# Relation products on four groups of 32 rows, and another sequence for gates and layer norms, in a two-layer graph transformer

## The diff under test

The relation matrices of 2 heads stand as a block on 32 rows. A tile takes four key products and four value products of 256 columns; the two of the same 32 rows go into one PSUM bank, relation by relation. One semaphore says that all eight are there. ScalarE copies the first two banks and VectorE the other two, keys and values of four heads each; TensorE waits for both copies before the next tile. For the outputs, ScalarE computes silu in place of the sigmoid, and that frees the bank; VectorE mixes by one operation per tile with inputs that were weighted ahead (`residuals_weighted`, at the start of each edge stage), takes mean and variance by `bn_stats` and `bn_aggr`, and normalizes by one or two operations per tile. ScalarE's squares are gone.

```diff
-ROWS_PE = 64
+ROWS_PE = 32
...
-        def related_at(k):
-            return ps[:, 4 + 2 * k:6 + 2 * k, :].rearrange("p g (r d) -> p g r d", d=ROWS_PE)
+
+
+        def related_at(part):
+            return ps[:, 4 + 2 * part:6 + 2 * part, :].rearrange("p g (r d) -> p g r d", d=ROWS_PE)
+
+        def lines_at(j, part):
+            width = 2 * ROWS_PE
+            return (table_rows[j].rearrange("p r (k c) -> p (r k) c", k=2)[:, :, part * width:(part + 1) * width]
+                    .rearrange("p r (g d) -> p g r d", d=ROWS_PE))
...
-                    pe.wait_ge(s_yu, n)
+                    pe.wait_ge(s_ye, n)
...
-                    pe.wait_ge(s_yu, min(b + 2, NBATCH))
+                    pe.wait_ge(s_ye, min(b + 2, NBATCH))
...
-                for k, (ready, copied) in enumerate(((s_tk, s_tkc), (s_tv, s_tvc))):
-                    if n * BT + j > 0:
-                        pe.wait_ge(copied, n * BT + j)
-                    for group in range(P // ROWS_PE):
-                        rows = slice(group * ROWS_PE, (group + 1) * ROWS_PE)
-                        mm = pe.matmul(bank(4 + 2 * k + group, P, 0, RELS * ROWS_PE), kv_t[b % 2][rows, k, j * P:(j + 1) * P],
-                                       rel_mats[rows, k, :, :].rearrange("p r d -> p (r d)"), start=True, stop=True)
-                    mm.then_inc(ready, 1)
+                if n * BT + j > 0:
+                    pe.wait_ge(s_lca, n * BT + j)
+                    pe.wait_ge(s_lcd, n * BT + j)
+                for k in range(2):
+                    for pair in range(P // ROWS_PE):
+                        rows = slice(pair * ROWS_PE, (pair + 1) * ROWS_PE)
+                        at = bank(4 + pair, P, 0, 2 * RELS * ROWS_PE).rearrange("p (r k d) -> p r k d", k=2, d=ROWS_PE)[:, :, k, :]
+                        mm = pe.matmul(at, kv_t[b % 2][rows, k, j * P:(j + 1) * P], rel_mats[rows, k, :, :], start=True, stop=True)
+                mm.then_inc(s_lr, 1)
...
-                        pe.wait_ge(s_cen2, b - 1)
+                        pe.wait_ge(s_res, b - 1)
...
-            def keys(l, b, j):
+            def lines_copied(l, b, j):
                 n = l * NBATCH + b
-                act.wait_ge(s_tk, n * BT + j + 1)
+                act.wait_ge(s_lr, n * BT + j + 1)
                 if n > 0:
                     act.wait_ge(s_t_out[j], 16 * n)
-                act.activation(table_rows[j][:, :, 0:HID].rearrange("p r (g d) -> p g r d", d=ROWS_PE), related_at(0), copy).then_inc(s_tkc, 1)
+                act.activation(lines_at(j, 0), related_at(0), copy).then_inc(s_lca, 1)
...
-                act.activation(gate.rearrange("p t c -> p (t c)"), ps[:, 3, 0:BN], ACT.Sigmoid).then_inc(s_ye, 1)
-
-            def squared(l, b):
-                n = l * NBATCH + b
-                act.wait_ge(s_cen, n + 1)
-                act.activation(squares[0], mixed, ACT.Square).then_inc(s_sq, 1)
+                act.activation(gate.rearrange("p t c -> p (t c)"), ps[:, 3, 0:BN], ACT.Silu).then_inc(s_ye, 1)
 
             def rooted(l, b):
                 act.wait_ge(s_var, l * NBATCH + b + 1)
-                act.activation(stats[0][:, 3, :], stats[0][:, 2, :], ACT.Sqrt).then_inc(s_sd, 1)
+                act.activation(roots[0], moments[0][:, :, 1], ACT.Sqrt, bias=eps_col[:, 0:1]).then_inc(s_sd, 1)
...
-                dve.tensor_copy(table_rows[j][:, :, HID:LINE].rearrange("p r (g d) -> p g r d", d=ROWS_PE), related_at(1)).then_inc(s_tvc, 1)
+                dve.wait_ge(s_lr, n * BT + j + 1)
+                dve.tensor_copy(lines_at(j, 1), related_at(1)).then_inc(s_lcd, 1)
...
-            def per_tile(k, row):
-                return stats[k][:, row, :].unsqueeze(2).broadcast_to([P, BT, HID])
-
-            def centred(k, source, out_ap, done):
-                chained(dve.tensor_reduce(stats[k][:, 0, :], source, AX.X, ALU.add))
-                chained(dve.tensor_scalar(stats[k][:, 0, :], stats[k][:, 0, :], 1.0 / HID, None, ALU.mult))
-                dve.tensor_tensor(out_ap, source, per_tile(k, 0), ALU.subtract).then_inc(done, 1)
-
-            def variances(k, squared, n, done):
-                dve.wait_ge(squared, n + 1)
-                chained(dve.tensor_reduce(stats[k][:, 1, :], squares[k], AX.X, ALU.add))
-                dve.tensor_scalar(stats[k][:, 2, :], stats[k][:, 1, :], 1.0 / HID, EPS, ALU.mult, ALU.add).then_inc(done, 1)
-
-            def deviations(k, roots, n):
-                dve.wait_ge(roots, n + 1)
-                chained(dve.reciprocal(stats[k][:, 3, :], stats[k][:, 3, :]))
+            def measured(k, source, done):
+                for j in range(BT):
+                    own.step(dve.bn_stats(halves[k][:, j, :], source[:, j, :]))
+                own.wait()
+                for j in range(BT):
+                    ins = dve.bn_aggr(moments[k][:, j, :], halves[k][:, j, :])
+                ins.then_inc(done, 1)
+
+            def deviations(k, rooted, n):
+                dve.wait_ge(rooted, n + 1)
+                chained(dve.reciprocal(roots[k], roots[k]))
+
+            def residuals_weighted(l):
+                dve.wait_ge(s_et, NBATCH * (l + 1))
+                chained(dve.tensor_scalar(alpha_part[:, :], alpha[:, :], -1.0, 1.0, ALU.mult, ALU.add))
+                for b in range(NBATCH):
+                    tiles = slice(b * BT, (b + 1) * BT)
+                    own.step(dve.tensor_tensor(emb[:, tiles, :], emb[:, tiles, :], alpha_part[:, tiles].unsqueeze(2).broadcast_to([P, BT, HID]), ALU.mult))
 
...
-            def gated(l, b):
+            def mixes(l, b):
                 n = l * NBATCH + b
                 dve.wait_ge(s_ye, n + 1)
                 if n > 0:
                     dve.wait_ge(s_emb, n)
-                y_ps = ps[:, 3, 0:BN].rearrange("p (t c) -> p t c", t=BT)
-                dve.tensor_tensor(mixed, y_ps, gate, ALU.mult).then_inc(s_yu, 1)
-
-            def mixes(l, b):
-                n = l * NBATCH + b
-                rows_now = emb[:, b * BT:(b + 1) * BT, :]
+                for j in range(BT):
+                    t = b * BT + j
+                    ins = dve.scalar_tensor_tensor(out=mixed[:, j, :], in0=gate[:, j, :], scalar=alpha[:, t:t + 1], in1=emb[:, t, :], op0=ALU.mult, op1=ALU.add)
+                ins.then_inc(s_yu, 1)
                 dve.wait_ge(s_yu, n + 1)
-                chained(dve.tensor_tensor(mixed, mixed, rows_now, ALU.subtract))
-                chained(dve.tensor_tensor(mixed, mixed, alpha[:, b * BT:(b + 1) * BT].unsqueeze(2).broadcast_to([P, BT, HID]), ALU.mult))
-                chained(dve.tensor_tensor(mixed, mixed, rows_now, ALU.add))
-                centred(0, mixed, mixed, s_cen)
+                measured(0, mixed, s_var)
 
             def embeddings(l, b):
                 n = l * NBATCH + b
+                dve.wait_ge(s_var, n + 1)
+                for j in range(BT):
+                    own.step(dve.scalar_tensor_tensor(out=mixed[:, j, :], in0=mixed[:, j, :], scalar=moments[0][:, j, 0:1], in1=gain[:, :],
+                                                      op0=ALU.subtract, op1=ALU.mult))
                 deviations(0, s_sd, n)
-                chained(dve.tensor_tensor(mixed, mixed, per_tile(0, 3), ALU.mult))
-                chained(dve.tensor_tensor(mixed, mixed, gain[:, :].unsqueeze(1).broadcast_to([P, BT, HID]), ALU.mult))
-                dve.tensor_tensor(emb[:, b * BT:(b + 1) * BT, :], mixed, shift[:, :].unsqueeze(1).broadcast_to([P, BT, HID]), ALU.add).then_inc(s_emb, 1)
+                for j in range(BT):
+                    ins = dve.scalar_tensor_tensor(out=emb[:, b * BT + j, :], in0=mixed[:, j, :], scalar=roots[0][:, j:j + 1], in1=shift[:, :],
+                                                   op0=ALU.mult, op1=ALU.add)
+                ins.then_inc(s_emb, 1)
 
...
-                def heads_centred(b):
+                def heads_measured(b):
                     dve.wait_ge(s_hy, b + 1)
+                    measured(1, ps[:, 4 + b % 2, 0:BN].rearrange("p (t c) -> p t c", t=BT), s_var2)
+
+                def results(b):
                     if b > 1:
                         dve.wait_ge(s_out[b % 2], 16 * BT * (b // 2))
-                    centred(1, ps[:, 4 + b % 2, 0:BN].rearrange("p (t c) -> p t c", t=BT), result[b % 2], s_cen2)
-                    dve.wait_ge(s_cen2, b + 1)
-
-                def results(b):
+                    dve.wait_ge(s_var2, b + 1)
                     deviations(1, s_sd2, b)
-                    dve.tensor_tensor(result[b % 2], result[b % 2], per_tile(1, 3), ALU.mult).then_inc(s_res, 1)
+                    for j in range(BT):
+                        ins = dve.tensor_scalar(result[b % 2][:, j, :], ps[:, 4 + b % 2, j * HID:(j + 1) * HID], moments[1][:, j, 0:1], roots[1][:, j:j + 1],
+                                                ALU.subtract, ALU.mult)
+                    ins.then_inc(s_res, 1)
+
+                def currents(b):
+                    n = o * NBATCH + b
+                    dve.wait_ge(s_var, n + 1)
```

(104 more changed lines are left out.)

## The program it belongs to

```python
# 3125 nodes, 100000 edges sorted by dst, 8 node types, 8 relations, 8 heads of 16, 2 layers
def gt_layer(x, src, dst, ntype, etype, Wk, Wq, Wv, Wa, pri, Watt, Wmsg, skip, g, b):
    k = typed_linear(x, ntype, Wk).reshape(n, H, HS)      # weights by the node's type
    q = typed_linear(x, ntype, Wq).reshape(n, H, HS)
    v = typed_linear(x, ntype, Wv).reshape(n, H, HS)
    k_j, q_i, v_j = (k[src], q[dst], v[src])
    kw = rel_apply(k_j, etype, Watt)                      # 16x16 per head and relation
    a = (kw * q_i).sum(-1) * pri[:, etype].T / SQRT_D
    alpha = softmax of a over the edges with the same dst
    m = rel_apply(v_j, etype, Wmsg)
    agg = jax.ops.segment_sum(alpha[..., None] * m, dst, num_segments=n)
    out = jax.nn.silu(typed_linear(agg.reshape(n, HID), ntype, Wa))
    al = jax.nn.sigmoid(skip[ntype])[:, None]
    out = out * al + x * (1.0 - al)
    mu = out.mean(-1, keepdims=True)
    var = ((out - mu) ** 2).mean(-1, keepdims=True)
    return (out - mu) / jnp.sqrt(var + EPS) * g + b
# emb = two such layers; result = layernorm(x + emb @ Wff + bff)
```

## Where the time went without the edit

| what | value |
|---|---|
| median of 3 runs | 2691.58 us (2688.12 to 2692.11) |
| the profiled execution, its time and span | 2689.34 us, 2687.5 us |
| busy: TensorE matmuls, VectorE, ScalarE, GpSimd | 1703.9, 1654.6, 965.6, 1796.9 us |
| first node stage, relation products seen within | about 155 to 240 us |
| there, a batch (tile products at 177.12, 192.37 and 207.54 us in the chain) | 15.2 us |
| second node stage | about 1286 to 1480 us |
| last stage | about 2524 to 2687 us |
| granted TensorE clock, 170 to 230 us, 1350 to 1400 us, 2600 to 2687 us | 1.00, 0.90, 0.50 |

### One profiled run, no edit

One profiled execution on the slowest core, in us unless ns is written; L12 is line 12 of the kernel. 1 busy time (PEld: TensorE's weight loads), 2 busy tenths in 40 slices (PEclk: granted clock), 3 DMA queues, 4 the chain that ended last, 5 costly groups with the idle time before them and its releaser, 6 DMA issues.

```text
span 2687.5 us, 44549 instructions
## 1 busy us (share of the span) xinstructions
PE 1703.9 (63%) x9043; PEld 1393.8 (52%) x9043; DVE 1654.6 (62%) x3880; ACT 965.6 (36%) x1628; POOL 1796.9 (67%) x1865
## 2 busy tenths in 40 slices
PE   1655576676766676676578367666766676667564
PEld 0432465565655565565344356655655565556353
DVE  6243567676666666677465467666666666666464
ACT  0324333343334333343355234333333333433231
POOL 4646777777777777774534777777777777777342
PEclk9988677767777777777689677767676767667555
DMA  5756888887878887876245688888888888887310
GB/s 138 210 197 210 240 249 254 234 241 233 253 232 241 233 253 230 241 233 174 67 188 202 196 258 243 251 242 237 244 245 247 235 249 247 243 236 229 92 24 11
DMA packets 622703, 569.85 MB, mean 212 GB/s; under 512 B 92749, under 2 KB 548765, under 8 KB 616102
## 3 DMA queue, kind: packets, MB, share of 16 engines
q0 software_dynamic: 91520, 269.32, 33.3%
q1 hardware_dynamic: 246642, 152.62, 19.7%
q10 hardware_dynamic: 284288, 145.57, 18.7%
HBM read 392.61 MB, written 191.20 MB: 217 GB/s over the span
## 4 chain that ended last, share of the span: by engine, by line
PE 40%; ACTq 18%; issue 16%; ACT 10%; DVE 5%; SPq 3%; DMA 2%; POOL 2%; POOLq 0%; DVEq 0%
PE ps L996 19%; ACTq L1206 8%; PE ps L950 7%; ACTq L1207 7%; ACT small L1195 4%; ACT small L1237 3%; ACTq L1242 3%; PE ps L853 3%; PE ps L981 2%; PE ps L982 2%; PE ps L971 2%; PE ps L833 2%; SPq L591 1%; SPq L590 1%; PE ps L785 1%
## 5 line engine op out<-in xcount | busy, mean ns | idle before, releaser
L722 POOL DMA_INDIRECT big<-line_table,slot_idx x1568 | 1504.1, 959 | 501.8 <-issue 457.9
L996 PE MATMUL ps<-big 128*128 128x136 f32 x3136 | 647.0, 387 | 9.9 <-DVE big L1663 5.2
L996 PEld LDWEIGHTS ps<-big 128*128 128x128 f32 x3136 | 614.2, 289 | 54.2 <-issue 50.4
L950 PE MATMUL ps<-big,small 128*128 128x128 f32 x3136 | 539.2, 326 | 78.9 <-DMA big<-q_table 46.2
L950 PEld LDWEIGHTS ps<-big,small 128*128 128x128 f32 x3136 | 465.0, 228 | 95.0 <-issue 59.0
L1195 ACT ACTIVATE small<-small,part_minus 128x1024 f32<-128x1024 bf16 x196 | 223.5, 1140 | 683.9 <-issue 651.3
L1663 DVE TENSOR_TENSOR big<-big,ps 128x512 f32<-128x512 f32 x392 | 243.1, 682 | 286.6 <-ACT small L1219 284.6
L1237 ACT ACTIVATE small<-ps 128x408 f32<-128x408 f32 x588 | 265.1, 471 | 367.2 <-PE ps L996 362.9
L971 PE MATMUL ps<-ident,small 128*128 128x128 f32 x98 | 46.2, 471 | 523.7 <-ACT small L1212 503.0
L971 PEld LDWEIGHTS ps<-ident,small 128*128 128x128 f32 x98 | 17.7, 181 | 542.3 <-ACT small L1212 520.9
L1617 DVE TENSOR_TENSOR big<-big,ps 128x512 f32<-128x512 f32 x392 | 265.0, 676 | 54.3 <-PE ps L950 41.1
(11 more groups left out here) (230 smaller groups left out, 1712.5 us busy)
## 6 DMA issues: line engine op xcount, KB each, us to landing
row_table<-small ACTq DMA_DIRECT2D x196, 408.0 KB
big<-q_table SPq DMA_DIRECT2D x1078, 64.0 KB
small<-rel_rows SPq DMA_DIRECT2D x98, 512.0 KB
big<-q_table ACTq DMA_DIRECT2D x490, 64.0 KB
row_table<-small ACTq DMA_DIRECT2D x98, 272.0 KB
big<-line_table,slot_idx POOLq DMA_INDIRECT x1568
small<-reset_rows SPq DMA_DIRECT2D x196, 64.0 KB
small<-row_table SPq DMA_DIRECT2D x196, 8.5 KB
```

Of the source, the lines that this page charges most:

```text
L722: pool.indirect_dma_start(out=lines[:, e.b, t, :], out_offset=None, in_=line_table, in_offset=bass.IndirectOffsetOnAxis(ap=slot_idx[e.b][: ...
L950: mm = pe.matmul(bank(j % 2, P, t % QT * P, (t % QT + 1) * P), spread[:, t, :], window[e.u][:, t, :], start=True, stop=True)
L996: mm = pe.matmul(bank(2 + (UNITS * e.r + unit) % BANKS, P, at, at + SUMS), hot[e.u][:, t, :], lines[:, e.b, t, AT_SUMS:LINE], start=True, ...
```

## Measured

The edit saved 1.4% of the run time.

The changed kernel takes 2655.32 us (median of 4 runs, 2649.93 to 2656.47) against 2691.43 us before: a ratio of 0.9864, 95% interval 0.9847 to 0.9881, or some 36 us less. The span of the profiled execution went from 2687.5 to 2648.1 us.

A forecast was written before the change was run, and what follows sets the result against it. The prediction saw the change act in two node stages and the last stage, with edge stages of some 2,200 us running the same program. 4 + 28 + 14 - 6 = 40 us less gave 2,652 us, range 2,628 to 2,675.

The forecast's parts named there:

- four terms: Whole kernel: 4 us first node stage, 28 us second layer's, 14 us last stage, minus 6 us for weighting residuals.
- Last stage: Last stage, 16.6 us a batch: about 1.5 us a batch goes, 12 us, and 2 us at the end.
- The tile's products: Relation products of a tile in the node stages: about 1.2 us instead of 1.99, with four groups at once.
- Second node stage: Second layer's node stage, 21.3 us a batch: about 4 us x 7, or 28 us, less, two serial batches included.
- First node stage: First layer's node stage, 15.2 us a batch: about 0.5 us less a batch, 4 us in all, waits eating the rest.
- Weighting the residuals: Start of each edge stage on VectorE: eight multiplications of about 0.69 us, 11 us, of which 6 counted as cost.

## Review

### Why the prediction was right, and where it missed

The forecast was 2,652 us, 40 us less; 36 us less was measured (2655.32 after 2691.43, ratio 0.9864). The sum held, but two of its four terms did not, and their errors had opposite signs: that part is luck.

**Main cause.** The new sequence for the outputs (silu that frees the bank, mean and variance from one statistics pass on VectorE, no square on ScalarE) brings most of it. With that part alone, and the relation products of before, the kernel took 2664.54 us, 22.6 us less than before in the same session. With the new products alone it took 2680.9 us, 6.2 us less. The 7 us that are missing to 36 are no larger than the uncertainty of the three differences together. The traces show 3.6 us of such a surplus in the second node stage, where the two parts gave 10.0 and 3.0 us alone and 16.6 together. Which piece of the new sequence brings how much was not measured apart.

**Last stage: right.** The forecast took 1.5 us a batch and 2 us at the end, 14 us. The batch went from 16.6 to 15.1 us, and from the last gather to the last store the time went from 197.2 to 181.0 us; with the new outputs alone it was 180.3, with the new products alone 195.9. The 1.5 us all lie between the output products and the next transposes: 7.22 us from the start of the one to the start of the other before (2572.76 to 2579.98 us), 5.73 after (2561.27 to 2567.00), while the rest of a batch took 9.4 us in both. In that stretch lay a square and its reduction; now lies there the load of the square root's table (1.28 us) and the root. Of the 15.1 us that a batch still takes, TensorE is busy for 11.4, at a granted clock of 0.50.

**The tile's products: right.** 1.2 us was forecast by halving 1.99, 1.15 us measured. That they run at the same time because they use different rows is shown by a kernel in which all eight used the same 32 rows: 7.19 us a tile against 2.09 us for the changed kernel at the same granted clock of 0.50.

By the Trainium skill, "TensorEngine Tiling (Array Packing)", section "PSUM Bottleneck", the copy out of PSUM may become the bottleneck after TensorE got four times faster, and both ScalarE and VectorE should be used for it. Here both copy, the products got 1.7 times faster, and the trace agrees: TensorE waits 1.5 us between the last tiles, and with half of each copy left out the kernel took 2636.14 us, 49.7 us less than before in the same session, where the changed kernel had 36.1.

**Second node stage: the step that failed.** The forecast said that "nearly all of 4 x 0.8 us comes back" there, since other TensorE work stands between all tiles, and counted 28 us with the start. The stage went from 189.9 to 173.3 us, 16.6 us less, of which the products alone had 3.0. Over four of its batches (from the reciprocal before the aggregates of one batch to that of the fourth after it) a batch took 21.6 us before, 20.7 with the new products alone, 20.3 with the new outputs alone, and 18.7 with both. So 0.9 us a batch came back by the products, not 3.2. Three things were missed:

- Behind one of the four tiles TensorE waits for the next aggregates, and VectorE's queue to them held the reduction of a square that ScalarE takes behind three copies, which start when the products by node type end. Before, the reduction began as VectorE's copy of the values ended; with the new products alone that copy ended sooner, but VectorE then waited 0.57 us for the square. From the start of the tile's products to the transposes of the aggregates: 5.59 us before, 5.70 with the new products alone (1394.75 to 1400.45), 4.79 with the new outputs alone (1377.79 to 1382.58), 3.97 with both. The shorter product counts there only once the square is gone, which fits that the two parts together give more there than their sum.
- Between other tiles TensorE waits for the copies. In the changed kernel the chain of waits goes from a tile's products (1358.15 us) over VectorE's copy (1359.37) to the next tile's products (1360.74). With half of each copy left out a batch of this stage took 17.4 us instead of 18.7.
- At the end of the stage no other work is left to put between tiles. There the product and its copies, formerly overlapped at 2.53 us a tile, take turns. With the granted clock at 1.00 a turn took 2.65 us, so the shorter product gained nothing, and with the clock at 0.50, where it was 0.99 before, it took 3.59 us. After the four batches above the rest of the stage took 53.7 us (1407.02 to 1460.7) against 52.6 before (1429.43 to 1482.0): the gain of 2.9 us a batch stopped there. Why the clock fell stays open. In the changed kernel and with the new products alone it was 0.50 at the end of this stage, before and with the new outputs alone 0.99 and 0.98.

**First node stage: the batch as forecast, the stage less.** The forecast was 4 us, 0.5 us a batch; a batch went from 15.2 to 14.5 us, and from the first store of queries to the first gather the time went from 91.1 to 88.8 us. Another 4.4 us were gone ahead of that store, but the kernel with the products of before had 3.6 of them too, and in every other kernel that was run, but the one with all products on the same rows, the store came by 151.3 us where it had come at 155.3. There is one trace of the kernel before, so whether that is chance stays open.

**Weighting the residuals: a cost that wasn't there.** The forecast counted 6 us against the change. With the weighting left out, so that the unweighted rows are added, the kernel took 2658.23 us, no less than with it, and the first edge stage took 1047.4 against 1047.7 us. VectorE has that time free at the start of an edge stage. So 11 us too much in the second node stage and 2 in the first stood against 6 us for a cost that wasn't there, 2 us too little in the last stage and the 4.4 us at the kernel's start that nobody forecast. That these nearly cancel is how the sum came so close.

### What to carry to other kernels

Before counting a shorter operation on an engine's path, look at what ended each wait behind it, and at what would end it next: where that is another engine's queue that starts from an earlier event, the saving stops there until that queue is shortened too. When a rearrangement fills all PSUM banks with one result and frees them together, price each place of the schedule where no other work stands between product and copy, and the end of the stage in particular; there product and copy add up (2.65 us a tile here where the longer product, overlapped, had 2.53), and the granted clock may be another one than before (0.50 here, for 3.59 us). A change that takes a round trip to another engine out of a chain can be worth more than its busy time says: the new outputs shortened a batch of the last stage by 1.5 us, all of it in the chain from the output products to the next transposes.

### What the runs showed of the hardware

- Products on four different groups of 32 rows ran at the same time (a tile in 1.15 us at the upper clock level, 2.09 us at a granted clock of 0.50), on the same rows one after another (16 passes in 7.19 us at 0.50). In which order they stood in the queue made no difference: 1.17 us with neighbours on the same rows. The trace doesn't name a pass's rows, so how TensorE gets there stays open.
- Four VectorE operations of 128x128 with a scalar of the partition took 1.13 us together, one of 128x512 with a broadcast operand 0.69 us; four `bn_stats` of 128x128 took 0.87 and four `bn_aggr` 0.38 us. VectorE's busy time fell by 33 us (1654.6 to 1621.6), less than the 39.4 us by which the span fell.
